# Inputs and weights laid out so that each load is one contiguous run per partition

### What does this kernel compute?

```python
def block(xn):
    z, xBC, dt = split(xn @ W_in, [512, 512 + 768])
    dt = softplus(dt + dt_bias)
    x, B, C = split(silu(causal_conv(xBC, conv_w) + conv_b), [512, 640])
    y = ssd(x * dt, dt * -exp(A_log), B, C) + x * D
    y = y * silu(z)
    y = y * rsqrt(mean(y * y) + EPS) * rms_w
    return layernorm(xn + y @ W_out) * ln_g + ln_b

def ffn(xn):
    return tanh(xn @ weight @ aux_weight1 @ aux_weight2 + bias)

x = hidden_states                  # (2, 4096, 256) float32
xn = layernorm(x)
out = x + block(xn) + ffn(xn)
```

### Which lines change?

Host code lays the arrays out in DRAM partition by partition. x becomes (128, 32, 256) with all blocks of a partition side by side, so that a group of three blocks is a run of 3 KB per partition; a partition's run starts 32 KB after that of its neighbour. The projection weights are cut into the five pieces in which they are loaded, each with both halves of the contraction side by side, in DRAM and in SBUF. The three 256x256 weights and the output weights become runs of 2 KB and 4 KB. The order of transfers and the calls of every engine stay as they were; the readers of the weights get views of the new places. The first three x blocks are still loaded one by one in pieces of 1 KB per partition. Stores are unchanged.

```diff
 def program(nc, x, small_in, w_in, w_out, ln_g, ln_b, f1t, f2t, f3, f_bias, out):
-    x_t = x.rearrange("(b p) d -> p b d", p=P)
+    x_t = x
...
-        win = lay[:, 0:nw].rearrange("p (k n) -> p k n", k=KD)
...
+        def win(at, w):
+
+            return lay[:, KD * at:KD * (at + w)].rearrange("p (k n) -> p k n", k=KD)
...
             def load_weights(at, w, done):
-                sp.dma_start(win[:, :, at:at + w], w_in[:, :, at:at + w]).then_inc(done, 16)
+                sp.dma_start(lay[:, KD * at:KD * (at + w)], w_in[:, KD * at:KD * (at + w)]).then_inc(done, 16)
...
             for s_, f_ in ((f1s, f1t), (f2s, f2t), (f3s, f3)):
-                sp.dma_start(s_, f_.rearrange("(k p) n -> p k n", p=P)).then_inc(l_f, 16)
+                sp.dma_start(s_, f_).then_inc(l_f, 16)
...
-            sp.dma_start(wo[:, :, :], w_out.rearrange("(k p) n -> p k n", p=P)).then_inc(l_wo, 16)
+            sp.dma_start(wo[:, :, :], w_out).then_inc(l_wo, 16)
...
             def conv_high(part):
...
-                s.activation(wh[:, :, CC + at:CC + at + w], win[:, :, fr:fr + w], ACT.Copy).then_inc(h_conv, 1)
+                s.activation(wh[:, :, CC + at:CC + at + w], (win(WB, P + H)[:, :, 0:P] if part == 0 else win(fr, w)), ACT.Copy).then_inc(h_conv, 1)
...
     z, xc, bc, cc, dt = np.split(a["w_in"], (DI, 2 * DI, 2 * DI + NS, DI + CONV), 1)
-    w_in = np.concatenate([bc, dt, xc, z, cc], 1).reshape(KD, P, -1).transpose(1, 0, 2)
-    rest = {n: a[n] for n in ("w_out", "ln_g", "ln_b", "f1t", "f2t", "f3", "f_bias")}
+    parts = [np.concatenate([bc, dt], 1), xc[:, 0:2 * P], xc[:, 2 * P:], z, cc]
+    w_in = np.concatenate([w.reshape(KD, P, -1).transpose(1, 0, 2).reshape(P, -1) for w in parts], 1)
+    rows = rows.reshape(-1, P, D).transpose(1, 0, 2)
+    rest = {n: a[n] if a[n].ndim == 1 else a[n].reshape(-1, P, D).transpose(1, 0, 2) for n in ("w_out", "ln_g", "ln_b", "f1t", "f2t", "f3", "f_bias")}
```

More of the change, by code:

```diff
@@ L568, in z_low @@
                 pool.wait_ge(h_z, 1)
-                g.tensor_tensor(wl[:, :, ZC:ZC + DI], win[:, :, WZ:WZ + DI], wh[:, :, ZC:ZC + DI].bitcast(F32), ALU.subtract).then_inc(r_z, 1)
+                g.tensor_tensor(wl[:, :, ZC:ZC + DI], win(WZ, DI), wh[:, :, ZC:ZC + DI].bitcast(F32), ALU.subtract).then_inc(r_z, 1)
             def c_low():
@@ L573, in c_low @@
                 pool.wait_ge(h_z, 2)
-                g.tensor_tensor(wl[:, :, at:at + P], win[:, :, WT:WT + P], wh[:, :, at:at + P].bitcast(F32),
+                g.tensor_tensor(wl[:, :, at:at + P], win(WT, P), wh[:, :, at:at + P].bitcast(F32),
                                 ALU.subtract).then_inc(r_z, 1)
@@ L942, in conv_low @@
                 dve.wait_ge(h_conv, part + 1)
-                v.tensor_tensor(wl[:, :, CC + at:CC + at + w], win[:, :, fr:fr + w],
+                v.tensor_tensor(wl[:, :, CC + at:CC + at + w], (win(WB, P + H)[:, :, 0:P] if part == 0 else win(fr, w)),
                                 wh[:, :, CC + at:CC + at + w].bitcast(F32), ALU.subtract).then_inc(r_conv, 1)
@@ L947, in dt_split @@
                 dve.wait_ge(l_part[0], 16)
-                cols = slice(WB + P, WB + P + H)
-                v.tensor_copy(wdt[:, :, 0:H], win[:, :, cols]).then_inc(r_dt, 1)
+                v.tensor_copy(wdt[:, :, 0:H], win(WB, P + H)[:, :, P:P + H]).then_inc(r_dt, 1)
                 dve.wait_ge(r_dt, 1)
-                v.tensor_tensor(wdt[:, :, H:2 * H], win[:, :, cols], wdt[:, :, 0:H].bitcast(F32), ALU.subtract).then_inc(r_dt, 1)
+                v.tensor_tensor(wdt[:, :, H:2 * H], win(WB, P + H)[:, :, P:P + H], wdt[:, :, 0:H].bitcast(F32), ALU.subtract).then_inc(r_dt, 1)
             def negate_a():
@@ L1521, in conv_high @@
                 act.wait_ge(l_part[part], 16)
-                s.activation(wh[:, :, CC + at:CC + at + w], win[:, :, fr:fr + w], ACT.Copy).then_inc(h_conv, 1)
+                s.activation(wh[:, :, CC + at:CC + at + w], (win(WB, P + H)[:, :, 0:P] if part == 0 else win(fr, w)), ACT.Copy).then_inc(h_conv, 1)
             def zc_high():
                 act.wait_ge(l_z, 16)
-                s.activation(wh[:, :, ZC:ZC + DI], win[:, :, WZ:WZ + DI], ACT.Copy).then_inc(h_z, 1)
+                s.activation(wh[:, :, ZC:ZC + DI], win(WZ, DI), ACT.Copy).then_inc(h_z, 1)
                 act.wait_ge(l_c, 16)
                 at = CC + TC * P
-                s.activation(wh[:, :, at:at + P], win[:, :, WT:WT + P], ACT.Copy).then_inc(h_z, 1)
+                s.activation(wh[:, :, at:at + P], win(WT, P), ACT.Copy).then_inc(h_z, 1)
             def f_inner_out(m):
```

### Where does the old version spend its time?

The page is one execution under the profiler, slowest core; times in us unless marked ns, Lnnn a source line. Parts: engine busy times, 40 slices in busy tenths (PEclk is TensorE's granted clock), DMA queues, the critical chain, the costliest instruction groups (busy, mean ns, idle before and its releaser), DMA issues.

```text
span 223.3 us, 4220 instructions; the slowest of 8 cores (222.4 to 223.3 us)
## 1 busy us (share of the span) xinstructions
PE 201.3 (90%) x1184; PEld 162.6 (73%) x1184; DVE 189.0 (85%) x413; ACT 184.4 (83%) x337; POOL 146.1 (65%) x310
## 2 busy tenths in 40 slices
PE   0559979999999999998999999999999999999980
PEld 0227968768678969757877767798888888888880
DVE  1386999999999998999996657898989999979994
ACT  2367999999999999996959999999998699697430
POOL 7432173946789487721968478735489796998872
PEclk9999999999999999999999999999999999999999
DMA  4997504002021000000000000000000000000002
GB/s 96 240 311 199 106 0 142 4 1 72 0 70 47 4 3 0 0 3 0 0 0 4 0 0 4 0 1 0 3 1 0 26 0 23 1 26 0 26 25 70
DMA packets 8618, 8.45 MB, mean 38 GB/s; under 512 B 658, under 2 KB 8340, under 8 KB 8596
## 3 DMA queue, kind: packets, MB, share of 16 engines
q1 hardware_dynamic: 8452, 8.14, 13.3%
q10 hardware_dynamic: 144, 0.05, 0.1%
HBM read 7.14 MB, written 1.05 MB: 37 GB/s over the span
## 4 chain that ended last, share of the span: by engine, by line
PE 55%; DVE 18%; issue 8%; ACT 7%; POOL 5%; DMA 3%; SPq 1%; POOLq 0%; ACTq 0%; DVEq 0%
PE conv L1963 14%; DVE u L966 12%; PE zf_bank L1963 8%; PE yd_bank L2139 6%; PE tok L1963 5%; PE st_bank L2062 4%; DMA xin<-in_x_dram 3%; PE st_bank L2146 3%; PE st_bank L2152 3%; PE tok L2045 2%; ACT u L1611 2%; PE tok L2130 2%; PE tok L2114 2%; PE yd_bank L2158 1%; ACT L1624 1%
## 5 line engine op out<-in xcount | busy, mean ns | idle before, releaser
L966 DVE SCALAR_TENSOR_TENSOR u<-conv,smalls,u 128x384 f32<-128x384 f32 (+1 forms) x174 | 102.1, 597 | 14.4 <-ACT u L1611 11.3
L1963 PE MATMUL conv<-xhl,wh 128*128 128x388 f32 (+1 forms) x232 | 63.9, 358 | 3.8 <-DVE u L966 2.2
L1963 PEld LDWEIGHTS conv<-xhl,wh 128*128 128x128 f32 x232 | 39.4, 188 | 15.1 <-issue 11.7
L1611 ACT ACTIVATE u<-conv,smalls 128x384 f32<-128x384 f32 (+1 forms) x58 | 38.0, 659 | 6.9 <-PE conv L1963 6.4
L1963 PE MATMUL conv<-xhl,wl 128*128 128x388 f32 (+1 forms) x116 | 38.7, 333 | 0.0
L556 POOL TENSOR_TENSOR xw<-xr,wts 128x512 f32<-128x512 f32 x24 | 24.9, 1043 | 17.2 <-ACT xr L1632 16.8
L1624 ACT ACTIVATE xs<-u 128x768 f32<-128x768 f32 (+3 forms) x36 | 24.8, 700 | 0.7 <-DVE u L966 0.5
L2062 PE MATMUL st_bank<-xw,bt 128*128 128x512 f32 x48 | 23.2, 592 | 0.0
L1963 PEld LDWEIGHTS conv<-xhl,wl 128*128 128x128 f32 x116 | 21.8, 188 | 0.0
L1548 ACT ACTIVATE xn<-xin,shift,rs 128x256 f32<-128x256 f32 x32 | 16.9, 597 | 3.7 <-POOL shift L399 3.5
L922 DVE BATCH_NORM_STATS2 st<-xin 128x6 f32<-128x256 f32 x32 | 11.6, 414 | 9.0 <-DMA xin<-in_x_dram 8.9
(11 more groups left out here) (196 smaller groups left out, 494.2 us busy)
## 6 DMA issues: line engine op xcount, KB each, us to landing
xin<-in_x_dram SPq DMA_DIRECT2D x9, 384.0 KB, 5.2
out_dram<-obuf SPq DMA_DIRECT2D x8, 128.0 KB, 1.7
lay<-in_w_in_dram SPq DMA_DIRECT2D x2, 256.0 KB, 5.3
lay<-in_w_in_dram SPq DMA_DIRECT2D x1, 512.0 KB, 6.9
mm<-in_w_out_dram SPq DMA_DIRECT2D x1, 512.0 KB, 6.1
xin<-in_x_dram SPq DMA_DIRECT2D x3, 128.0 KB, 2.4
lay<-in_f1t_dram SPq DMA_DIRECT2D x1, 256.0 KB, 7.7
lay<-in_f2t_dram SPq DMA_DIRECT2D x1, 256.0 KB, 8.1
```

The source lines that it names most:

```text
L966: v.scalar_tensor_tensor(out=u[:, ct, 0:w], in0=conv_bank(k, ct)[:, at:at + w], scalar=cw[:, ct, t:t + 1], in1=u[:, ct, 0:w], op0=ALU.mult ...
L1611: s.activation(u[:, ct, 0:w], conv_bank(k, ct)[:, LEAD:LEAD + w], ACT.Identity, bias=cb[:, ct:ct + 1], scale=cw[:, ct, HALO:TAPS]).then_in ...
L1963: last = mul(to, a, c, start=i == 0, stop=i == len(pairs) - 1)
```

### What were the times without the change?

| | us |
|---|---|
| measured time, median of 3 | 226.15 (226.14 to 226.21) |
| profiled execution, its own time | 225.05 |
| its span on the slowest core | 223.3 |
| spans of the eight cores | 222.4 to 223.3 |
| TensorE busy | 201.3 (90%) |
| VectorE busy | 189.0 (85%) |
| ScalarE busy | 184.4 (83%) |
| GpSimd busy | 146.1 (65%) |
| loads of x groups of 384 KB, median from issue to landing | 5.2 |
| load queue: packets, MB | 8452, 8.14 |
| packets under 512 B, under 2 KB, under 8 KB | 658, 8340, 8596 of 8618 |

### Faster or slower?

Change in run time: -0.42%.

The changed kernel takes 224.74 us (median of 22 executions), the kernel before 226.03 us (22 executions beside it). The ratio is 0.9958, with a 95% interval of 0.9944 to 0.9971: 0.4% faster, clear of noise and small.

What follows compares the result with a forecast made beforehand. Prediction: loads bound the first 19 us, then TensorE is nearly full. A landing 0.8 to 1.4 us earlier, capped by ScalarE's 1.48 us idle and partly lost in call order, gives about 1.0 us off: 225.15 us, range 223.9 to 226.6.

Steps and rivals of the forecast that it cites:

- Where the time is bound: First 19 us bound by loads, through the second x transfer; afterwards TensorE nearly full, busy 58.19 of 60 us from 60 to 120.
- What shortens the transfer: Load queue, 6 to 11.66 us: larger packets, 2 to 3 KB, shorten the full 5.7 us by 15 to 25%, an estimate.
- The size of the step: Second x transfer, 384 KB behind 648 KB of weights in one queue: lands 0.8 to 1.4 us earlier.
- The limit by ScalarE: Before the normalisation at 14.89 us: ScalarE ends weight copies at 13.42 and idles 1.48 us, which caps the gain that counts.
- The other side: x rows 32 KB apart read slower on all eight cores; landings about 0.8 us later, kernel 227.0 us; chance of slower 0.21.
- The sum: Whole kernel: about 1.0 us off, 226.15 to 225.15 us, passed on through the first conv matmul to the end.

### Why was the prediction right, and where its reason was wrong?

**The main cause.** The kernel is faster because the second x transfer (384 KB, the second group of x blocks, for which the first conv matmul waits) lands 0.68 us earlier on the mean of eight cores (10.48 instead of 11.16 us), and it does so because its own pieces are 3 KB long instead of 1 KB. With that one transfer put back to 1 KB pieces in the changed kernel it landed at 11.30 us and the kernel took 225.80 us, ratio 1.0007 (0.9975 to 1.0039): no gain is left. With only x laid out anew the transfer landed at 10.49 us and the ratio was 0.9950 (0.9929 to 0.9972).

One remainder is open. With only the weights laid out anew the transfer landed no earlier (11.16 us), yet the ratio was 0.9968 (0.9944 to 0.9991) and the mean span 0.30 us shorter. The kernel with the long weights and that one x transfer short had a mean span only 0.09 us under that of the kernel before. So the weights may be worth up to 0.3 us by a way that no trace here shows. The landing with only the weights changed is read from an execution whose own mean span, 223.04 us, was longer than the 222.73 of its series.

**Where the time is bound: right.** The prediction took the first 19 us as bound by the second x transfer and the rest as full. On every core of both traces the span is the start of the first conv matmul plus 204.1 to 204.4 us. Core 3 has that matmul at 19.02 before and 17.41 after, and spans of 223.3 and 221.6.

**What shortens the transfer: wrong.** The prediction held that longer packets let the full queue move its bytes 15 to 25% faster. Between 6 and 11 us the queue moved 5% more (1.28 instead of 1.22 MB per core). The long pieces of x were no faster per byte: 200.1 ns for 3 KB after, 64.0 ns for 1 KB before, 15.4 and 16.0 bytes per ns. The estimate leaned on the 279 GB/s that the queue reached from 12 to 19 us, but there too most pieces were of 1 KB, and from 11 to 19 us they took 54.7 ns each: that rate did not come from longer pieces. With only x changed the same 1.91 MB had been moved by 11 us as before, and the transfer still came 0.68 us sooner. With only the weights changed 10% more had been moved (2.10 MB) and it came no sooner, at 11.16. The Trainium skill says in "Perfetto Trace Analysis", section "DMA Optimizations", that larger DMAs use the memory's bandwidth better and that small ones, under 2 KB, have a significant overhead each. Read of pieces, the 10% more bytes with longer weight pieces agree with that, the 3 KB pieces of x against the 1 KB pieces do not, and neither explains the landing.

What does is the crowd: at 7 us about seven transfers are under way together, issued and not landed. Holding back all that is issued behind the second x transfer on every core, with 1 KB pieces everywhere, brought its landing from 11.16 to 10.20 us. So later transfers take something from an earlier one. How much went by the length of the earlier one's own pieces, whatever the others had: in four traces with 1 KB pieces in it and nothing held back it landed at 11.16 to 11.30 us, in four with 3 KB pieces at 10.33 to 10.54.

How it lands earlier can be read from its semaphore, which rises in 16 steps, the last of them being the landing. Means of eight cores, in us:

| kernel | pieces of the second x transfer | first step | mean of the 16 | last step |
|---|---|---|---|---|
| before | 1 KB | 8.87 | 10.04 | 11.16 |
| before, once more | 1 KB | 8.76 | 9.92 | 11.18 |
| only x laid out anew | 3 KB | 9.35 | 9.84 | 10.49 |
| only the weights laid out anew | 1 KB | 8.49 | 9.62 | 11.16 |
| full change | 3 KB | 8.70 | 9.54 | 10.48 |
| full change, this transfer short | 1 KB | 8.85 | 9.98 | 11.30 |
| before, all behind it held back | 1 KB | 8.83 | 9.54 | 10.20 |

With only x changed the mean step comes just 0.1 to 0.2 us sooner, but the last one 0.7 us sooner and the first one 0.5 us later: the steps are closer together (1.1 us from first to last instead of 2.3). With only the weights changed the mean step comes 0.3 to 0.4 us sooner and the last one does not. So long pieces in the transfer itself mainly cut how far the last part of it falls behind the others. Taken as one step per DMA engine, which the records do not name, this is 16 engines that are less out of step. The Trainium skill says in "DMA: Bandwidth & Descriptors", section "Queues, rings and completion order", that each engine takes the pieces of one queue in order, but that later ones may finish before earlier ones. No record here tells the engine of a piece, so no run shows that order; pieces of the next x transfer did begin 2.4 us before the last one of the second when that one alone had 1 KB pieces. Why shorter pieces let the last part fall behind no run here shows.

**The size of the step: over.** Forecast were 0.8 to 1.4 us earlier, measured 0.68 on the mean; on core 3 it was 1.6, on core 6 the transfer came 0.7 us later than before. Of the 0.68 us 0.56 reached the normalisation of the second x group (14.42 to 13.86 us) and 0.43 the first conv matmul in the profiled execution (18.55 to 18.12). The first 0.12 us went at the limit by ScalarE. The other 0.13 went on cores 0 and 4, where six matmuls in front of the transposes took 2.77 and 2.76 us instead of 1.46 on core 3, and the first conv matmul came 4.56 and 4.79 us after the start of the normalisation instead of 4.13. The granted clock reads 1.00 there, so why they were slow is not shown.

**The issue.** The prediction left it out. The queue needs 1.37 instead of 1.90 us for three pieces of weights, and the second x transfer is issued 0.53 us earlier. That was a tempting cause and it is none: issued 0.39 us later again, the transfer landed at 10.33 us and the mean span was 222.32 us, as with the full change.

**The limit by ScalarE: there, but read from the wrong place.** The prediction let at most 1.48 us count, the idle time on core 3 between the weight copies, taken as ending at 13.42 us, and the normalisation. On core 3 the normalisation then started 1.61 us earlier, more than that limit, because the copies themselves now end at 13.05 us. And core 3, the slowest core, had the most room: over the eight cores the idle time was 0.09 to 1.48 us before, 0.67 on the mean. After the change the normalisation stands right behind the copies on four cores, with no idle time, and with 0.23 and 0.26 us on two more.

**The other side: in part right.** The rival was that x rows 32 KB apart in DRAM are read more slowly. The first x block did land 0.2 us later (3.40 against 3.19), and at 3.18 with x stored transfer by transfer, that is, with the rows of each transfer side by side. It does not reach the end, because the statistics wait for the third block. That block came late on single cores, its statistics at 7.55 us on one core after the change and at 7.02 on one with the second x transfer issued later. Without the distance the latest were 6.48 us (only the weights changed) and 6.71 (x stored transfer by transfer), and with only x changed, distance and all, 5.77. So the distance alone does not make it late; whether it adds to a late one is open.

**The sum: near, in part by luck.** The prediction took 1.0 us off, 225.15 us. By the ratio the measured time fell by 0.95 us; the medians, 226.03 and 224.74, lie 1.29 apart. The forecast put all of it down to a faster queue, which is not what happened, and its earlier landing was too large for the mean core. The mean span fell by 0.67 us (223.03 to 222.36), and the slowest core, which is what the time measures, by 0.82 us on the mean. The forecast did not have the difference between the two, and it goes with the clock. Before, 0.6 cores per execution had a mean granted clock under 0.991 and a span of 224.5 us, against 222.9 for the others; after, 0.2 cores. What such a core looks like is seen on core 6 with only the weights changed. Timeline of TensorE, start and busy time:

```profile
11.32 1.46 PE L1971 MATMUL st_bank<-blank 128*128 128x512 bf16 x6
...
16.09 0.55 PE L1980 MATMUL zf_bank<-ident,xn 128*128 128x128 f32 x3 [1.53 <-ACT xn L1550]
...
16.84 2.77 PE L1971 MATMUL st_bank<-blank 128*128 128x512 bf16 x6
```

and by stretch:

```profile
10.00:20.00 10.00, 6.96 (x30) 3.89 (x31) 7.12 (x22) 6.54 (x14) 3.36 (x9) 0.84 0.82 246
```

The same six matmuls take 1.46 and then 2.77 us: the granted clock has dropped from its upper level (2.4 GHz) to the lower (1.2 GHz) after TensorE had waited 1.53 us for the normalisation, and the first conv matmuls run at the lower level. The mean granted clock of the stretch is 0.84, between 18 and 20 us it is 0.50. This core's first conv matmul stood at 19.05 us and its span was 223.8, so it took 204.8 us from there, 0.5 more than the cores without such a drop. The wait alone does not bring the drop: core 3 of the kernel before waited 1.54 us at the same place, and its next six matmuls took 1.46 us. The counts of other runs go the same way: 0.6 to 1.1 such cores per execution in four series of kernels with the landing at 11.16 us or later, 0.27 with only the weights changed, and 0 to 0.23 in five with the landing at 10.54 or earlier. Why an earlier x transfer goes with fewer drops was not tried.

### What carries over to other kernels?

Several loads were under way on one queue here, and the length of a transfer's pieces decided less how fast the queue was than when the last part of that transfer landed. Give the transfer that the path waits for the longest pieces first, before touching the rest, and judge by its landing, not by GB/s or by the share of the engines. Read a limit on all cores before using it: the slowest core had twice the room of the mean one. Before crediting an earlier issue, issue it late again: behind a full queue it may be worth nothing.

### What was not expected of the hardware?

- A transfer with 1 KB pieces landed 1.0 us earlier (10.20 against 11.16) when nothing was issued behind it on any core.
- The 16 steps of the second x transfer's semaphore lay 2.3 us apart from first to last with 1 KB pieces and 1.1 us with 3 KB pieces when only x was changed, while their mean moved by 0.1 to 0.2 us. On core 6 of the changed kernel 14 of the 16 steps of the third x block had come by 5.09 us and the last two at 6.47 and 7.53.
- 1088-byte pieces of the first weights took 111.6 ns in the changed kernel, 9.8 bytes per ns, while 544-byte ones took 43.4 ns before, 12.5 bytes per ns. It is not the length alone: with only the weights changed the 1088-byte pieces took 88.1 ns, with x stored transfer by transfer 85.8.
- With the second x transfer 0.7 us earlier, the number of cores with a mean granted clock under 0.991 was 0.2 per execution instead of 0.6. That goes with about 0.3 us of the slowest core: without those cores it would have gone from 223.44 to 222.96 us, and with them it went from 224.01 to 223.19.
